# Combining and normalising each batch by itself ahead of the Mamba mixer

**Profile.** How to read it: one execution, slowest core, us unless ns; L and a number is a source line. 1 busy time by engine, 2 the same in 40 slices (tenths; PEclk the granted TensorE clock), 3 DMA queues, 4 the chain that set the end, 5 groups by cost and what they waited for, 6 DMA issues and landing times. The chain is left out here.

```text
span 378.1 us, 8687 instructions
## 1 busy us (share of the span) xinstructions
PE 321.4 (85%) x2326; PEld 289.0 (76%) x2326; DVE 250.4 (66%) x879; ACT 204.7 (54%) x484; POOL 210.4 (56%) x252
## 2 busy tenths in 40 slices
PE   7997999999990399799999999885989999999700
PEld 7886999999980386467777767884889999999600
DVE  4884665655440999677788997789956656545336
ACT  3653667667740233735739586255346676677320
POOL 4007777777461205275663778875077777765611
PEclk9999999999996595599999999968699999999965
DMA  6695555555435100000000000002145555554363
GB/s 171 182 335 176 173 196 175 179 189 197 176 121 198 46 1 2 0 0 2 1 0 2 3 0 1 3 0 73 41 134 191 194 185 175 195 190 168 106 229 111
DMA packets 29906, 42.72 MB, mean 113 GB/s; under 512 B 5363, under 2 KB 14757, under 8 KB 29861
## 3 DMA queue, kind: packets, MB, share of 16 engines
q1 hardware_dynamic: 23748, 29.58, 22.8%
q0 software_dynamic: 4096, 8.40, 7.7%
q10 hardware_dynamic: 2016, 4.20, 2.9%
HBM read 14.33 MB, written 7.34 MB: 57 GB/s over the span
## 5 line engine op out<-in xcount | busy, mean ns | idle before, releaser
L470 POOL DMA_INDIRECT XG<-xn_rows,rows_in x64 | 60.8, 950 | 55.5 <-DVE rows_in L1363 35.5
L749 PE MATMUL PS<-XT_all,W1B 128*128 x624 | 83.8, 277 | 2.8 <-DVE XT_all L1393 1.6
L761 PE MATMUL PS<-H,W2B 128*128 128x128 f32 x624 | 82.7, 276 | 0.0
L749 PEld LDWEIGHTS PS<-XT_all,W1B 128*128 128x128 f32 x624 | 75.8, 192 | 3.9 <-issue 3.7
L478 POOL DMA_INDIRECT y_rows<-YS,rows_out x64 | 62.1, 970 | 29.7 <-issue 15.9
L761 PEld LDWEIGHTS PS<-H,W2B 128*128 128x128 f32 x624 | 75.8, 192 | 0.4
L1077 ACT ACTIVATE H<-PS,W1B 128x128 f32<-128x128 f32 x156 | 48.7, 363 | 41.6 <-PE PS L749 39.2
L1414 DVE TENSOR_SCALAR YT_all<-PS,W2B 128x128 f32 x78 | 27.4, 351 | 63.8 <-PE PS L761 63.0
L1067 ACT ACTIVATE W1B<-W1S 128x516 f32 x78 | 49.4, 633 | 23.2 <-DMA W2S<-in_L_ffn_W 8.4
L1404 DVE TENSOR_SCALAR H<-PS,W1B 128x128 f32<-128x128 f32 x156 | 47.5, 346 | 5.5 <-PE PS L749 4.3
L612 PE MATMUL PS<-ones 128*128 128x128 f32 x196 | 35.8, 365 | 17.0 <-DVEq L1716 16.0
(11 more groups left out here) (204 smaller groups left out, 523.2 us busy)
## 6 DMA issues: line engine op xcount, KB each, us to landing
W2B<-W2S SPq DMA_DIRECT2D x78, 256.5 KB
W1S<-in_L_ffn_W SPq DMA_DIRECT2D x1, 2048.0 KB, 11.6
W2S<-in_L_ffn_W SPq DMA_DIRECT2D x8, 256.0 KB, 7.9
xn_rows<-XN ACTq DMA_DIRECT2D x8, 256.0 KB, 4.6
YT_all<-y_rows SPq DMA_DIRECT2D x4, 512.0 KB, 6.3
YT_all<-y_rows ACTq DMA_DIRECT2D x4, 512.0 KB, 6.4
X<-in_L_attn_x SPq DMA_DIRECT2D x4, 256.0 KB, 4.9
XG<-xn_rows,rows_in POOLq DMA_INDIRECT x64, 2.8
```

What stands on the lines that cost most here:

```text
L470: g.indirect_dma_start(out=XG[:, u, :], out_offset=None, in_=xn_dram, in_offset=bass.IndirectOffsetOnAxis(ap=rows_in[:, i:i + 1], axis=0)) ...
L749: last = mm(PS[2 + 2 * half + j % 2][:, c * P:(c + 1) * P], W1B[w][:, h * P:(h + 1) * P], XT_all[:, ds(start, P)], start=True, stop=True)
L761: last = mm(PS[1 + 6 * (j % 2)][:, 0:P], W2B[w][:, c * D:(c + 1) * D], H[w][:, c, :], start=(c == 0), stop=(c == HC - 1))
```

**Old kernel.**

| what | value |
|---|---|
| time, median of 3 (lowest to highest) | 381.77 us (381.04 to 382.17) |
| profiled execution: its own time / its span | 379.85 us / 378.1 us |
| busy share of the span: PE, DVE, ACT, POOL | 85%, 66%, 54%, 56% |
| expert outputs' four loads issued, first layer / second layer | 117.2 us / 360.8 us |
| PE clock granted, mean over the span | 0.905 of full |
| PE clock granted, 136.6 to 142.5 / 142.5 to 147.8 / 147.8 to 156.8 us | 1.00 / 0.52 / 0.50 of full |
| PE busy in 115.0 to 124.0 us, and in 124.0 to 130.0 us | 0.00 us, and 0.70 us |

**Reference program.**

```python
def _moe(x, Wr, br, W1, b1, W2, b2):
    logits = xt @ Wr + br
    top_vals, top_idx = jax.lax.top_k(logits, 2)
    gate = softmax(logits where chosen, else -inf)
    h = relu(einsum('td,edh->teh', xt, W1) + b1)
    y = einsum('teh,ehd->ted', h, W2) + b2
    return einsum('ted,te->td', y, gate)

def _mamba_block(x, ...):
    zxbcdt = einsum('bld,ed->ble', x, in_proj_w)      # z, xBC (4 blocks of 128), dt (4 heads)
    dt = softplus(zxbcdt[..., D_INNER + CONV_DIM:] + dt_bias)
    xBC = silu(causal_conv(xBC, 4 taps) + conv_b)
    h = h * exp(dt * A) + dt * x_t * B_t              # a scan over time, y = h . C_t
    y = rmsnorm((y + D * x_ssm) * silu(z)) * norm_w
    y = layernorm(out_proj(y) + x)
    return y

x = x + 0.5 * moe(layernorm(x)); x = x + mamba(layernorm(x)); x = x + 0.5 * moe(layernorm(x))
```

**Patch.** Ahead of the mixer (first expert layer only) only batch 0 is combined on DVE. For batches 1 and 2, ACT scales both results and POOL adds them; for batch 3 DVE adds the first, ACT scales and POOL adds the second. Each batch has its own statistics (DVE), its own reciprocal roots (two POOL instructions, a `pow`) and its own normalised rows: DVE writes those of batches 0 and 3, ACT those of 1 and 2. PE turns and projects batch by batch, with 12 instead of 26 filling matmuls ahead. The taps of batch 0 move: those of block 0 stand before the rows of batch 3, those of block 2 go between the steps of the softplus chain, and those of block 3 follow `la`. In both layers all four loads are issued by SP, in the order 0, 1, 2, 3; before, SP loaded 0 and 1, and ACT 3 and 2. In the second layer the combining is shared out as before.

```diff
--- before.py
+++ after.py
@@ -258,6 +258,8 @@
         s_xf = sem("s_xf")
         s_wrm = sem("s_wrm")
         s_wrc = sem("s_wrc")
+        s_var0 = sem("s_var0")
+        s_root0 = sem("s_root0")
         s_root1 = sem("s_root1")
         s_root2 = sem("s_root2")
         s_root3 = sem("s_root3")
@@ -353,10 +355,10 @@
 
         def wait_xn(engine, g):
 
-            if g == 1:
-                engine.wait_ge(s_xn[1], NT + NC)
+            if g in (1, 2):
+                engine.wait_ge(s_xn[1], NT + g * NC)
             else:
-                engine.wait_ge(s_xn[0], NC * max(g, 1))
+                engine.wait_ge(s_xn[0], NC * (1 if g == 0 else 2))
 
         def load_outputs(engine, layer, groups):
             for u in range(YS_RING):
@@ -406,12 +408,12 @@
                     if layer * SLOT_TILES + j >= TRIO:
                         sp_.wait_ge(s_ytw, layer * SLOT_TILES + j - TRIO + 1)
                     sp_.dma_start(W2B[w][:], W2S[:, ds(e, 1), :].rearrange("p a d -> p (a d)")).then_inc(s_w2[w], 16)
-                load_outputs(sp_, layer, (0, 1))
+                load_outputs(sp_, layer, range(BATCH))
             for g in range(BATCH):
                 if g < BATCH - 1:
                     sp_.wait_ge(s_comb, 2 + g + 1)
                 else:
-                    sp_.wait_ge(s_comb_pool, 2)
+                    sp_.wait_ge(s_comb_pool, 4)
                 sp_.dma_start(of[:, g * NC:(g + 1) * NC, :], X[:, g * NC:(g + 1) * NC, :]).then_inc(s_out, 16)
             sp_.wait_ge(s_out, 16 * BATCH)
 
@@ -479,11 +481,35 @@
                                              out_offset=bass.IndirectOffsetOnAxis(ap=rows_out[:, i:i + 1], axis=0)
                                              ).then_inc(s_sc[u], 16)
 
-                xb = X[:, NT - NC:NT, :]
-                pool.wait_ge(s_gated, 2 * layer + 1)
-                st.link(g.tensor_tensor(xb, xb, Y1[:, NT - NC:NT, :], ALU.add))
-                pool.wait_ge(s_gated, 2 * layer + 2)
-                g.tensor_tensor(xb, xb, Y2[:, NT - NC:NT, :], ALU.add).then_inc(s_comb_pool, 1)
+            def add_output(k, g_, gated):
+                xb = X[:, g_ * NC:(g_ + 1) * NC, :]
+                pool.wait_ge(s_gated, gated)
+                return g.tensor_tensor(xb, xb, (Y1, Y2)[k][:, g_ * NC:(g_ + 1) * NC, :], ALU.add)
+
+            def root(out, square, least, lo, hi):
+                st.link(g.tensor_scalar(rv[:, lo:hi], square, least, None, ALU.add))
+                return g.tensor_tensor(out[:, lo:hi], rv[:, lo:hi], minus_half[:, lo:hi], ALU.pow)
+
+            def root0(k):
+                lo, hi = k * NC, (k + 1) * NC
+                pool.wait_ge(s_var0, hi)
+                root(rs, mv[:, lo:hi, 1], EPS, lo, hi).then_inc(s_root0, 1)
+
+            def join_first():
+                st.link(add_output(0, 1, 1))
+                add_output(1, 1, 2).then_inc(s_comb_pool, 1)
+                root0(0)
+                st.link(add_output(0, 2, 3))
+                add_output(1, 2, 4).then_inc(s_comb_pool, 1)
+                root0(1)
+                pool.wait_ge(s_comb, 2)
+                add_output(1, 3, 5).then_inc(s_comb_pool, 1)
+                root0(2)
+                root0(3)
+
+            def join_last():
+                st.link(add_output(0, 3, 6))
+                add_output(1, 3, 7).then_inc(s_comb_pool, 1)
 
             def mixer():
                 def segments(q, u):
@@ -510,15 +536,11 @@
 
 
                 pool.wait_ge(s_par, PARAMS)
-                for k in (1, BATCH - 1):
+                for k in (2, 3):
                     wait_xn(pool, k)
                 for k in range(BATCH):
                     xb = X[:, k * NC:(k + 1) * NC, :]
                     g.tensor_tensor(xb, xb, lnb[:].unsqueeze(1).broadcast_to([P, NC, D]), ALU.add).then_inc(s_lnb, 1)
-                def root(out, square, least, lo, hi):
-                    st.link(g.tensor_scalar(rv[:, lo:hi], square, least, None, ALU.add))
-                    return g.tensor_tensor(out[:, lo:hi], rv[:, lo:hi], minus_half[:, lo:hi], ALU.pow)
-
                 def root1(k):
                     lo, hi = FINAL[k]
                     pool.wait_ge(s_oc, hi)
@@ -598,8 +620,10 @@
                 root3(4, 12)
                 root3(2, 16)
             experts(0)
+            join_first()
             mixer()
             experts(1)
+            join_last()
 
         @block.tensor
         def _(pe):
@@ -681,17 +705,15 @@
             def time_project(besides):
 
                 pe.wait_ge(s_near, 1)
-                keep_busy(26)
-                for groups in ((0, 1), (2, 3)):
-                    for k in groups:
-                        wait_xn(pe, k)
-                        turn(1, k, XN)
-                    if 0 in groups:
+                keep_busy(12)
+                for k in range(BATCH):
+                    wait_xn(pe, k)
+                    turn(1, k, XN)
+                    if k == 0:
                         besides(0)
-                    for k in groups:
-                        last = small(1, k, PS[2], WT[:, DT0:DT0 + HEADS], HEADS)
-                    if 0 in groups:
-                        besides(1)
+                    last = small(1, k, PS[2], WT[:, DT0:DT0 + HEADS], HEADS)
+                    if k < 2:
+                        besides(k + 1)
                 last.then_inc(s_small, 1)
 
             def weights():
@@ -931,7 +953,7 @@
 
 
                 time_project(lambda m: project(0, m))
-                for m in range(2, TAPS + 2):
+                for m in range(3, TAPS + 2):
                     project(0, m)
                 for b in range(BATCH):
                     batch(b, b == BATCH - 1)
@@ -961,7 +983,7 @@
                       scale=rs[:, t:t + 1]).then_inc(s_xn[1], 1)
 
             def store(n, g):
-                act.wait_ge(s_xn[1], (n // 2) * (NT + NC) + (g + 1) * NC)
+                act.wait_ge(s_xn[1], (n // 2) * (NT + 2 * NC) + (g + 1) * NC)
                 act.dma_start(xn_dram.rearrange("(p t) d -> p t d", p=P)[:, g * NC:(g + 1) * NC, :],
                               XN[:, g * NC:(g + 1) * NC, :]).then_inc(s_xnd, 16)
 
@@ -983,14 +1005,18 @@
                 store(0, BATCH - 1)
 
             def time_project(besides):
+                act.wait_ge(s_xnd, 16 * BATCH)
+                turned(1, 0)
+                besides(0)
+                besides(1)
                 act.wait_ge(s_rs, 2)
-                act.wait_ge(s_xnd, 16 * BATCH)
                 apply(1, range(NC, 2 * NC))
-                for g in range(BATCH):
-                    turned(1, g)
-                    if g == 1:
-                        besides(0)
-                        besides(1)
+                turned(1, 1)
+                act.wait_ge(s_rs, 3)
+                apply(1, range(2 * NC, 3 * NC))
+                besides(2)
+                turned(1, 2)
+                turned(1, 3)
 
             def turned_last(k):
                 lo, hi = FINAL[k]
@@ -1007,7 +1033,7 @@
                 last.then_inc(s_scaled, 1)
 
             def last_rows(k):
-                act.wait_ge(s_rs, 2 + TURN_AT[k])
+                act.wait_ge(s_rs, 3 + TURN_AT[k])
                 apply(2, range(*FINAL[k]))
 
             def last_logits():
@@ -1102,14 +1128,14 @@
                 for m in leaves_at(SLOT_TILES - 1) + leaves_at(SLOT_TILES):
                     copy_out(m)
 
-                load_outputs(act, layer, (BATCH - 1, 2))
-                act.wait_ge(s_yl[BATCH - 1], 16 * (layer + 1))
-                for k, Yk in enumerate((Y1, Y2)):
-                    for t in range(NT - NC, NT):
-                        last = A(Yk[:, t, :], Yk[:, t, :], ACT.Copy, scale=gate[:, k, t:t + 1])
-                        if t < NT - 1:
-                            st.done(last)
-                    last.then_inc(s_gated, 1)
+            def gated(layer, g, k):
+                act.wait_ge(s_yl[g], 16 * (layer + 1))
+                Yk = (Y1, Y2)[k]
+                for t in range(g * NC, (g + 1) * NC):
+                    last = A(Yk[:, t, :], Yk[:, t, :], ACT.Copy, scale=gate[:, k, t:t + 1])
+                    if t < (g + 1) * NC - 1:
+                        st.done(last)
+                last.then_inc(s_gated, 1)
 
             def mixer():
                 def tap(n, m):
@@ -1205,8 +1231,7 @@
                 time_project(lambda m: tap(0, m))
                 act.wait_ge(s_sp, 1)
                 A(sp[1][:], sp[0][:], ACT.Exp, scale=-1.0).then_inc(s_spe, 1)
-                for m in range(2, TAPS):
-                    tap(0, m)
+                tap(0, 3)
                 for m in range(TAPS + 2):
                     silu(0, m)
                 load_table(ACT.Exp)
@@ -1221,10 +1246,17 @@
             first_logits()
             weights()
             experts(0)
+            gated(0, 1, 0)
+            gated(0, 1, 1)
+            gated(0, 2, 0)
+            gated(0, 2, 1)
+            gated(0, 3, 1)
             mixer()
 
             last_logits()
             experts(1)
```

(77 more changed lines are left out.)

**Forecast.** Bound: one chain of output loads, DVE combining and normalising, time projection, softplus chain to la, and the mixer's first tile. 381.8 - 3.0 (mixer's start) - 1.3 (end) = 377.5 us, range 374.5 to 381.0.

**After the run.** The change made the kernel slower: 386.69 us (median of 10; 382.62 to 388.81) against 381.33 us (median of 10; 378.42 to 383.02) measured beside it. The profiled execution took 383.34 us with a span of 381.5 us and a mean granted clock of 0.897 (379.85, 378.1 and 0.905 before).

What follows compares the result with a forecast made beforehand.

Steps and rivals of the forecast that it cites:

- The time steps start near 143.8 instead of 147.86, a gain of 4.0 us: Ahead of the mixer: PE transposes and projects batch by batch behind ACT, so the time steps start 4.0 us earlier.
- up to -5 if PE holds its full clock: Mixer's start, near 160.31 before: moves by about -2.2 us, or up to -5 at full PE clock; -3.0 taken.
- The order of the queues: Ahead of the time steps: last small projection waits for batch 3 through ACT's queue, now also holding taps and scalings; unsized.
- The rows are normalised near 129: Combining ahead of the mixer: batch 0's rows normalised near 129; before, DVE came to the first batch's rows at 134.53.
- Batch 0 lands 1.2 us earlier; the end gains 1.3 us: Output loads: batch 0, alone first on its queue, lands about 1.2 us earlier; last stores begin about 1.3 us earlier.
- The softplus chain is 1.6 us shorter, and 3.4 us come back between la and the mixer: Before the mixer: three taps leave the 8.7 us softplus chain, saving 1.6; behind la, with a projection, they cost 3.4.
- The strongest way to slower, 383.5 us: Ahead of the mixer: taps and projection behind la, loads no earlier, POOL delaying batch 3 outweigh gains; slower 0.06.

**Why the prediction was wrong.**

The forecast was 377.5 us, faster by 1.1%; measured were 386.69 us against 381.33, slower by 1.27% (0.88% to 1.66%) in the ratio.

**The main cause.** The changed order lets PE's clock drop to half early in the stretch between the expert layer and the mixer. PE now turns, waits for ACT's copy and projects one batch at a time, with 12 instead of 26 filling matmuls ahead; the granted clock was 0.50 to 0.52 from 134 to 146 and 0.50 again from 150 to 162, where the kernel before had 1.00 until about 142.5 us. At it a projection takes 2.05 us instead of 1.1, and the small ones of a batch 1.87 instead of 1.06. With 54 filling matmuls added ahead of the changed kernel's first transposes and in its waits, and nothing else altered, the clock stood at 1.00 from 132 on and the kernel took 379.42 us, ratio 0.9920 to before instead of 1.0127; the mixer started 5.4 us earlier. Filling matmuls in the waits of the kernel before, 27 there, held its clock too and moved the mixer's start by 1.4 us and the time not measurably (0.9998). Where PE's clock is held in both, the change is a gain of 0.8% (0.2 to 1.3%). The mean granted clock of whole executions points the same way: 0.88 in the changed kernel, 0.90 in the kernel before, 0.92 in the changed kernel with the filling. The clock is not the only cause. Three further costs of the new order (an ACT queue that holds up batch 1's rows, DVE held up beside POOL, taps put behind `la`) took together 5.0 us up to the mixer, and with the clock kept the gain of the new loads, 1.15% by themselves, from showing: with those three mended and the clock left alone the kernel took 380.41 us (0.9975), with both mended 374.42 us (0.9834). In time the clock is worth 2.1% (1.5 to 2.6%), the three together 1.5% (1.0 to 2.0%), and POOL's additions moved behind DVE's first rows alone 1.3% (0.7 to 1.9%), more than the trace of that kernel explains; so the clock is the largest of them by its median and by its trace, and the order of sizes is not shown beyond that.

This is in line with the Trainium skill, page "TensorE: Matmul & The Clock Gate", section "Part 1: The HAM clock gate", by which the clock follows how busy PE has lately been and idle gaps between bursts bring it to half. The changed kernel's trace agrees: its clock fell near 132, when PE had stood still for 1.9 us before the first transposes and for 0.75 us before the first projection, and it worked in short pieces with waits of 0.7 to 3.3 us from then on. What makes the clock fall at one wait and not at another is not shown: before, it fell at a wait of 0.70 us, and with the filling it stayed at 1.00 through one of 1.3 us.

**Point by point:**

- *The time steps start near 143.8 instead of 147.86, a gain of 4.0 us.* This is the step that failed. The forecast let PE transpose and project batch by batch behind ACT, with the last small projection waiting for batch 3. They started at 149.18: counted from the issue of the loads, which takes out what the part ahead varies by, 32.64 us instead of 30.69, so 1.95 us later than before. Batch 3 was not what they waited for: its rows were written by 138.54, and PE came to them at 146.77. The walk took PE's and ACT's work in one queue after the other too lightly, and the clock as a possible extra: it offered "up to -5 if PE holds its full clock" and never asked whether the new order would lose the clock that the old one had. With the clock held they started 28.43 us after the issue, 2.3 us earlier than before; with the queue order, the contention and the taps mended as well, 4.0 us earlier, the figure forecast, but only then.
- *The order of the queues* was named as a delay but not sized. ACT's rows of batch 1 stood behind a tap that waited for a projection: they began at 137.04, and at 133.83 with the order back. Even so they would have come no earlier than before the change, 17.2 us after the loads' issue against 17.5. With that order back alone the time steps started 2.6 us earlier and the time was 383.72 us (1.0063).
- *The rows are normalised near 129.* They began at 126.89 and took 3.16 us instead of 1.11, since POOL added batch 2 at the same time. That DVE could be held up by the helper it was given was missed altogether. With POOL's additions put behind these rows alone the mixer started 2.0 us earlier and the kernel took 382.49 us (1.0001).
- *Batch 0 lands 1.2 us earlier; the end gains 1.3 us.* Right, and hardly mis-sized: 1.6 and 1.3 us. The new loads alone, put into the kernel before, made it 376.54 us, ratio 0.9885.
- *The softplus chain is 1.6 us shorter, and 3.4 us come back between la and the mixer.* Right: 1.9 and 3.6 us. With block 3's taps put ahead of `la` again, and the rest of the change left, the kernel took 385.06 us (1.0121), so the exchange, a loss of 1.7 us by these figures and of 2.6 us in that kernel's trace, can't be told in the time.
- *The strongest way to slower, 383.5 us,* named three things. The taps behind `la` do cost, 1.7 to 2.6 us as above. POOL's serial work was feared for delaying batch 3, which did not happen; it cost 2.0 us by holding up DVE's rows of batch 0 instead. The loads on one queue were the gain. It left out the clock, worth 5.4 us up to the mixer.

What stays open: in the traces the changed kernel loses 3.6 us up to the mixer and some 0.4 us on to the end, where the ratio stands for 4.8 us and the medians are 5.4 us apart. Single executions of the two kernels differ by up to 2% in time and from 0.87 to 0.93 in mean clock; the changed kernel's trace is of one of its fastest, with a mean clock of 0.897 where its twelve lie between 0.868 and 0.898, so it rather understates the loss. Even with the instructions the same, the clock came back for some 3 us from 146 on in one trace and stayed at half in another, which moved the time steps by 1.9 us. What the clock does in the mixer and the second expert layer from one execution to the next was not followed.

**What to carry to other kernels.**

Handing a filled engine's work over in smaller pieces to let the next engine start earlier can leave that next engine waiting between pieces; where it is PE, look at the granted clock of the stretch, before and after, ahead of counting microseconds, and size the filling matmuls to the new waits. Work given to POOL should not run beside DVE instructions on the critical path of the kinds that it slowed here (below), and a copy or a tap that waits for something else should not stand ahead of what the next stage needs in an engine's queue. When a change bundles a transfer order with a schedule, time the transfer order alone: here it was a gain of 1.15% by itself.

**What the runs showed of the hardware.**

- DVE beside POOL, in one view of the changed kernel's line that writes the rows (durations ns, least/median/most):

```profile
L1318 DVE TENSOR_SCALAR XN<-X,mv,rs x8: 334/341/1415, 126.9 to 138.2; 128x128 f32<-128x128 f32 x8
```

  Two of the first four, of some 340 ns each, took 1306 and 1415 ns while two 128x512 POOL additions ran, and a DVE SCALAR_TENSOR_TENSOR on 128x4 elements took 1227 ns instead of some 150 beside another. POOL's additions kept their 1.27 us. The Trainium skill, page "SBUF — State Buffer", section "Who interferes with whom", has it as an exclusive lock of a port pair that DVE and GpSimd share, held for a whole instruction. These durations agree with it; DVE's statistics were not slowed, 0.87 us for four beside POOL's additions (at 122.78) and 0.86 us without (at 129.97).
- With four loads of 512 KB in order on one queue, DVE could begin on the first 3.6 to 4.0 us after its issue in eight traces, against 5.1 and 5.4 us in the two with two loads on each of two queues; from the second layer's issue to the end it was 16.05 to 16.34 us against 17.34 and 17.40.
- Filling matmuls that do no work took nothing measurable from DVE and ACT beside them: DVE's first four rows took 3.16 us in the changed kernel with the added filling and without it, ACT's four 1.64 us.
- The same instructions can be granted a different clock from one execution to the next: in 146 to 150 the changed kernel's trace has 0.91 and the one with block 3's taps ahead of `la` 0.50, with nothing different ahead of the time steps.
